# TensorE multiplies zeros into an idle bank in the waits of the opening and behind three scores

## The edit

VectorE first writes a 128x128 tile of zeros. TensorE multiplies it by itself at nine places, and nothing reads the results: nine times before the first convolution, twelve times behind the last, sixteen times in the front of batch 0 and eight times in that of batch 1 (into the bank of the attention, not in use yet), and five, five and ten times behind the three scores of the last batch but one (into bank 0). No product of before is removed.

```diff
--- before.py
+++ after.py
@@ -79,6 +79,7 @@
         mean_mat = sb("mean_mat", [P, P])
         center_mat = sb("center_mat", [P, P])
         ident = sb("ident", [P, P])
+        zeros = sb("zeros", [P, P])
         ones_row = sb("ones_row", [1, P])
         pick_gate_raw = sb("pick_gate_raw", [P, E])
         pick_gate = sb("pick_gate", [P, E])
@@ -255,6 +256,7 @@
         tok_mm, tok_relu, bn_part, tok_step, tok_act = (
             sem(n) for n in ("tok_mm", "tok_relu", "bn_part", "tok_step", "tok_act"))
         a_exp, a_ready, weights_made = sem("a_exp"), sem("a_ready"), sem("weights_made")
+        zeros_ready = sem("zeros_ready")
 
 
         F_MEAN, F_VAR, F_XI, F_Z, F_BC, F_DT, NF = 0, 1, 2, 4, 6, 7, 9
@@ -994,6 +996,7 @@
         @block.vector
         def _(dve):
 
+            dve.memset(zeros[:, :], 0.0).then_inc(zeros_ready, 1)
             dve.memset(x2[64:P, :, T_IN - 1:T_IN], 0.0).then_inc(x_padded, 1)
             dve.memset(ssm_in[:, 0:CONV - 1], 0.0)
             dve.memset(eps_col[:, 0:1], EPS)
@@ -1303,8 +1306,16 @@
         @block.tensor
         def _(pe):
             mm = nc.tensor.matmul
+
+            def fill(times, bank):
+
+                for _ in range(times):
+                    mm(bank[:, 0:P], zeros[:, :], zeros[:, :], start=True, stop=True)
+
             for s in (read_summed, down_mm, f_read, *a_read, p_read):
                 grant(pe, s)
+            pe.wait_ge(zeros_ready, 1)
+            fill(9, psum[:, 0, :])
             pe.wait_ge(tokw_loaded, 16)
             pe.wait_ge(x_padded, 1)
 
@@ -1315,6 +1326,8 @@
                 mm(y, tok_w_sb[:, 0, :], x2[:, b, 0:T], start=True, stop=False)
                 mm(y, tok_w_sb[:, 1, :], x2[:, b, 2:2 + T], start=False, stop=False)
                 mm(y, tok_w_sb[:, 2, :], x2[:, b, 4:4 + T], start=False, stop=True).then_inc(tok_mm, 1)
+            pe.wait_ge(tok_relu, 1)
+            fill(12, psum[:, 0, :])
             pe.wait_ge(tok_relu, B)
             pe.wait_ge(ident_step, 4)
             pe.wait_ge(pick_step, 4)
@@ -1332,10 +1345,14 @@
                 if b >= 3:
                     wait(pe, a_read[1], b - 2, 0)
                 mm(f, center_mat[:, :], cols(tok_y, b), start=True, stop=True).then_inc(f_mm.sem, 1)
+                if b < 2:
+                    fill((2, 8)[b], p_bank)
                 yield FRONT_AT["var"]
                 wait(pe, f_squared, b, 1)
                 wait(pe, f_read, b, F_VAR)
                 mm(f, mean_mat[:, :], f_square, start=True, stop=True).then_inc(f_mm.sem, 1)
+                if b == 0:
+                    fill(6, p_bank)
 
                 def conv(half, place):
                     for j in range(CONV):
@@ -1366,11 +1383,15 @@
                 for half in range(HALVES):
                     ins = mm(f, w_bc[:, half, :], xc[i][:, half, :], start=(half == 0), stop=(half == 1))
                 ins.then_inc(f_mm.sem, 1)
+                if b == 0:
+                    fill(2, p_bank)
                 for half in range(HALVES):
                     yield FRONT_AT[f"dt{half}"]
                     wait(pe, f_read, b, F_DT if b == 0 else F_DT + half)
                     mm(dt_bank(b, half)[:, 0:T], w_dt_sb[:, P * half:P * (half + 1)], bc_f32, start=True, stop=True)\
                         .then_inc(f_mm.sem, 1)
+                if b == 0:
+                    fill(6, p_bank)
 
             def add_group(b, i, g):
 
@@ -1487,6 +1508,8 @@
                                ones_row[0:1, 0:1], start=True, stop=True)
                     mm(place[:, 0:T], q_t[:, P * s:P * (s + 1)], k_t[:, :], start=True, stop=True)\
                         .then_inc(p_mm.sem, 1)
+                    if b == B - 2:
+                        fill((5, 5, 10)[s], psum[:, 0, :])
                 for s, (t0, n) in enumerate(TILES):
                     yield places["turn"][s]
                     if s == 0:
```

## What the kernel has to compute

```python
    h = _L0_tok_ref(x, L0_tok_W, L0_tok_b, L0_tok_gamma, L0_tok_beta)
    h = h + _L0_attn_ref(_layernorm(h, axis=-1), ...)   # state-space layer, 16 states
    h = h + _L0_ffn_ref(_layernorm(h, axis=-1), ...)    # two of eight experts for each batch
    h = h + _L1_attn_ref(_layernorm(h, axis=-1), L1_attn_kernel)
    h = h + _L1_ffn_ref(_layernorm(h, axis=-1), ...)    # eight experts choose their tokens
```

## Baseline

| what | value |
|---|---|
| time, median of 3 (lowest to highest) | 767.14 us (766.06 to 767.31) |
| the profiled execution: its own time, its span | 765.41 us, 763.6 us |
| mean granted TensorE clock, as a share of full speed | 0.868 |
| busy over the span: PE, DVE, ACT, POOL | 79%, 74%, 67%, 63% |
| granted clock, 0 to 10 and 10 to 20 us | 1.00, 1.00 |
| granted clock, 20 to 30, 30 to 40, 40 to 50, 50 to 60 us | 0.82, 0.67, 0.85, 0.50 |
| granted clock, 550 to 560 and 560 to 570 us | 0.72, 1.00 |
| issue of the last of the four input loads | 2.76 us |
| first product of the third batch | 11.26 us |
| spacing of the last layer's products, 551.6 to 555 us and from 557 us | 0.31 us, 0.17 us |

### One profiled run, no edit

The page is one execution under the profiler, slowest core; times in us unless marked ns, Lnnn a source line. Parts: engine busy times, 40 slices in busy tenths (PEclk is TensorE's granted clock), DMA queues, the critical chain, the costliest instruction groups (busy, mean ns, idle before and its releaser), DMA issues. The chain is left out here.

```text
span 763.6 us, 7587 instructions
## 1 busy us (share of the span) xinstructions
PE 602.7 (79%) x2128; PEld 387.4 (51%) x2128; DVE 566.6 (74%) x958; ACT 511.6 (67%) x967; POOL 477.5 (63%) x339
## 2 busy tenths in 40 slices
PE   7647265778878879888788896676698988979998
PEld 4324032444444545445445443333375867868897
DVE  2338988799689779778879969988362465658986
ACT  2266557767767768767777884553476778787675
POOL 1059997986877787876877787762341735543333
PEclk9778558898899699699799889798799999989999
DMA  6053622711620730550441361103100000000000
GB/s 154 0 215 120 225 84 79 259 40 57 242 89 4 254 130 3 189 189 9 171 177 41 101 237 53 46 11 125 56 6 13 10 1 1 17 32 1 12 12 22
DMA packets 17608, 66.58 MB, mean 87 GB/s; under 512 B 2822, under 2 KB 6430, under 8 KB 17502
## 3 DMA queue, kind: packets, MB, share of 16 engines
q1 hardware_dynamic: 17278, 65.87, 24.9%
q10 hardware_dynamic: 288, 0.23, 0.1%
HBM read 62.38 MB, written 2.18 MB: 85 GB/s over the span
## 5 line engine op out<-in xcount | busy, mean ns | idle before, releaser
L1086 DVE TENSOR_TENSOR_SCAN psum<-psum,scan_area 128x371 f32<-128x371 f32 x256 | 223.9, 919 | 47.9 <-ACT psum L845 27.4
L705 POOL TENSOR_TENSOR scan_area<-carried,b_area 128x1484 f32<-128x1484 f32 x63 | 193.2, 3073 | 32.7 <-DVE psum L1086 32.7
L845 ACT ACTIVATE psum<-carried,neg_a 128x371 f32<-128x371 f32 x256 | 135.1, 563 | 58.8 <-DVE scan_area L1068 58.7
L714 POOL TENSOR_TENSOR scan_area<-scan_area 128x742 f32<-128x742 f32 x64 | 96.0, 1500 | 66.5 <-DVE scan_area L1068 66.5
L1068 DVE TENSOR_TENSOR scan_area<-psum,c_area 128x742 f32<-128x742 f32 x128 | 118.5, 926 | 3.5 <-issue 0.5
L1248 DVE TENSOR_TENSOR hid_g<-hid,psum 128x742 f32<-128x742 f32 x64 | 59.3, 926 | 50.8 <-ACT hid L959 27.8
L1527 PE MATMUL psum<-x_parts,weights_hi 128*128 128x372 f32 x256 | 85.1, 368 | 6.6 <-ACT gates_hl L947 4.3
L959 ACT ACTIVATE hid<-psum,vecs 128x371 f32<-128x371 f32 x128 | 66.0, 568 | 29.1 <-PE psum L1527 28.6
L1385 PE MATMUL psum<-scan_area,ident 128*128 128x371 f32 x128 | 59.0, 559 | 16.5 <-POOL scan_area L716 16.5
L716 POOL TENSOR_TENSOR scan_area<-scan_area 128x371 f32<-128x371 f32 x64 | 62.2, 971 | 5.0
L1435 PE MATMUL psum<-xn,expert 128*128 128x371 f32 x128 | 54.4, 547 | 8.8 <-ACT hid L887 4.4
(11 more groups left out here) (222 smaller groups left out, 1195.0 us busy)
## 6 DMA issues: line engine op xcount, KB each, us to landing
b_area<-b_dram SPq DMA_DIRECT2D x32, 742.0 KB, 6.1
c_area<-c_dram SPq DMA_DIRECT2D x32, 742.0 KB, 4.2
expert<-moe SPq DMA_DIRECT2D x16, 514.5 KB, 4.1
weights_raw<-moe_w SPq DMA_DIRECT2D x4, 512.0 KB, 5.5
x_area<-xn SPq DMA_DIRECT2D x8, 185.5 KB, 2.1
out<-out_sb SPq DMA_DIRECT2D x8, 185.5 KB, 2.0
x_area<-x_t SPq DMA_DIRECT2D x1, 562.5 KB, 6.1
x_area<-x_t SPq DMA_DIRECT2D x1, 561.0 KB, 8.2
```

The lines of the kernel that those rows point to most:

```text
L705: pool.tensor_tensor(drive[g % 2], dtu[i][:, half:half + 1, :].to_broadcast([P, GROUP, T]), b_rows[:, GROUP * states:GROUP * (states + 1), ...
L714: pool.tensor_tensor(r[:, 0:2, :], r[:, 0:2, :], r[:, 2:4, :], ALU.add).then_inc(pairs_added.sem, 1)
L845: act.activation(ring[u % 2][:, k, 0:T], dt[i][:, half, :], ACT.Exp, scale=neg_a[:, at:at + 1])\
L1086: ins = dve.tensor_tensor_scan(h, h, drive[u // 2 % 2][:, UNIT * (u % 2) + k, :], 0.0, ALU.mult, ALU.add)
```

## A guess before measuring

In the opening and behind the scores, TensorE's own products, at the half clock, were taken to lie on the path that sets the end. Gains of 3.8 + 1.7 = 5.5 us gave 761.6 us, range 757.8 to 765.0 us.

## Measured

Run time went down by 0.62%.

The kernel takes 762.08 us (median of four runs, 760.82 to 764.07) against 767.22 us (766.06 to 767.44): ratio 0.9938, 95% interval 0.9915 to 0.9962, or 5.1 us less by the medians and 4.8 by the ratio. The prediction was 761.6 us. The profiled execution is the longest of the four, 764.07 us with a span of 762.3 us; it is 1.3 us shorter than the profiled one of before, so this one trace shows only part of the gain.

The account below looks back on a forecast made before the run.

Parts of the forecast that it names:

- the mechanism of the opening: In the opening, zeros fill TensorE's waits so the products behind them run at the full clock; 3.8 us, passed on.
- two large terms: Opening, batch 0: two layer-norm products gain about 0.6 us each, and the convolution of sixteen instructions about 2.0 us.
- The two small terms: Opening: 0.3 us from the first convolution, limited by its third batch's load, and some 0.3 us from batch 1's front.
- the 0.3 us: First convolution: two batches end near 9.3 instead of 11.26 us, but the third's load lands at about 11.0: 0.3 us.
- 1.7 us from the scores: Behind the scores: half of six turn products' 1.65 us plus 1.2 us from the last layer, 2.0 less 0.3 us.
- The feared delay: Behind the scores: ten zeros stand ahead of the gate product, whose reader runs at 547.90 us; 0.3 us taken off.
- the worst case: Ten zeros at half clock take 4.3 us, delay the gate's chain 2 us; opening's gain lost, 769 us; slower: chance 0.06.

## Looking back

### Why the prediction was right in its total and wrong in a main term

**The main cause.** The gain comes from the opening, where batch 0 runs alone and TensorE's products are on the path. Products of zeros in the waits keep TensorE at 2.4 GHz through the two layer-norm products and the convolution of batch 0: the granted clock rose from 0.82 to 1.00 at 20 to 30 us and from 0.67 to 1.00 at 30 to 40 us, and the convolution's sixteen instructions went from 7.25 to 5.26 us. With the opening's zeros alone the kernel took 761.79 us against 766.44 (ratio 0.9939, interval 0.9926 to 0.9953), as much as the whole change (0.9938). With zeros only behind the first convolution and in batch 0's layer norm it took 764.03 against 766.51 (ratio 0.9961, interval 0.9947 to 0.9974).

**Right: the mechanism of the opening and its two large terms.** The forecast was 3.8 us: 1.2 for two layer-norm products, 2.0 for the convolution, 0.3 for the first convolution, 0.3 for batch 1's front, all passed on by the pipeline. In the trace with the opening's zeros alone, VectorE's instructions start 0.15 us later than before at the end of the first convolution, 1.08 us earlier behind the layer norm and 3.18 us earlier at the first scan, which is 1.2 and 2.1 us; at the end it is 3.82 us. The timed runs give 4.65 us, with an interval of about 3.6 to 5.7. The two small terms aren't shown. Between the first scan and 71 us, where batch 1's front runs, the shift deepens by 0.75 us, but it does so by the same 0.75 us in the trace of the kernel with zeros behind the scores alone, which has none in the opening; so this is not what the zeros of batch 1's front gave. Two slips did no harm: the full clock comes three products behind the first and not four, and the convolution's 7.25 less 5.0 us is 2.25 and not 2.0; 1.99 us was measured.

**Right about the load, but the 0.3 us can't be seen.** The first convolution's first two batches do end 1.6 to 1.9 us sooner, and TensorE then waits for the second input load, as forecast. Without the nine zeros ahead of it the kernel takes 761.50 us against 766.44 (ratio 0.9937), no longer than with them, and in the traces the last statistics start 0.15 us later than before with the nine (opening's zeros alone) and 0.13 us later without. In one profiled execution the third batch started 0.5 us later than before, behind a wait of 2.01 us for the load, and ran its products at the half clock, so that the first convolution ended 2.3 us late. How many products run at the half clock at the start is itself not the same in every execution: in the four traces with no zeros ahead of the first convolution, the first pair at the full clock's 0.8 us is the fourth, the fourth, the fifth and the sixth. The Trainium skill, "TensorE: Matmul & The Clock Gate", under "What's actually happening", calls the number of cold matmuls at a kernel's start "run-variable". The traces agree.

**The step that failed: 1.7 us from the scores.** It was said that the products behind the three scores of the last batch but one run at the full clock and that their 2.0 us, less 0.3, last. The first half is so: the six products behind them took 0.94 us instead of 1.65, and the last layer's first products came at 0.17 us instead of 0.31, which moved VectorE 2.0 us forward. But at about 554.6 us, behind three unfilled waits of 0.97, 0.90 and 0.77 us, the clock fell to half again; the last layer's next products came at 0.31 us, and by 564 us 1.6 of the 2.0 us were given back. The 0.4 us left can't be told from nothing in the timed runs: with the zeros behind the scores alone the kernel took 766.72 us against 766.44 (ratio 1.0000, interval 0.9989 to 1.0012). With eleven more zeros in those three waits the clock stayed at 1.00, the 2.0 us stayed past 565 us, and the kernel took 758.42 us against 766.51 (ratio 0.9899, interval 0.9884 to 0.9914); in its trace another 1.7 us came between 610 and 640 us, where it also kept the full clock, without zeros there. So the forecast failed to follow the clock behind the products that it counted. That the total came out all the same is luck: the opening's timed gain is 4.65 us, 0.85 more than forecast, and the interval of the comparison itself spans about 1.8 us to either side.

**The feared delay didn't come.** The ten zeros behind the third score stand ahead of the gate product of the experts, and 0.3 us was taken off for that; the worst case was that they run at the half clock, 4.3 us long. They ran at the full clock, 2.40 us, and held the gate product back by 2.1 us; but its reader on VectorE started at 546.97 us, 0.93 us earlier than before and so nearly level with the 0.99 us by which that execution was ahead at the scores. The 0.3 us was not needed.

### What to carry to other kernels

Where TensorE's products lie on the critical path between short waits, look at the granted clock of each stretch and price every product at the level it will have, including those behind the next waits: products made faster only bring the next unfilled wait forward, and the clock can fall there, as it did here at 554.6 us. Fill the chain of waits up to where the work is dense, or expect most of the gain back. Zeros ahead of a load that ends last bought nothing that could be measured here. And when two traces are compared instruction by instruction, look for the same step in a trace that lacks the change at that place, before the step is credited to the change.

### What the runs showed of the hardware that was not expected

The clock fell in the whole change's trace at about 554.6 us behind waits of only 0.97, 0.90 and 0.77 us; with those three filled it stayed. In the opening a single wait of 2.01 us was followed by the half clock, and single waits of 1.45 and 1.76 us in two other executions were not. Products of zeros raise the clock as others do: behind the nine the first pair of the convolution took 0.86 us and the next 0.79 us, against 1.58 and 1.44 us before. A pair of the opening's instructions starts every 1.24 us in the slow stretches and every 0.62 us in the others, a product of the last layer every 0.31 and every 0.17 us. The Trainium skill, "TensorE: Matmul & The Clock Gate", under "What's actually happening", lists two states of the clock, 1.2 GHz and 2.4 GHz, and none between. The traces agree.
